# Three attention layers: head groups inside query chunks, one list of steps, and the value product whole between two score products

**Profile.** The page is one execution under the profiler, slowest core; times in us unless marked ns, Lnnn a source line. Parts: engine busy times, 40 slices in busy tenths (PEclk is TensorE's granted clock), DMA queues, the critical chain, the costliest instruction groups (busy, mean ns, idle before and its releaser), DMA issues. The chain is left out here.

```text
span 3159.4 us, 51808 instructions
## 1 busy us (share of the span) xinstructions
PE 2721.5 (86%) x18352; PEld 1309.7 (41%) x18352; DVE 2066.2 (65%) x4525; ACT 1344.9 (43%) x2598; POOL 236.5 (7%) x709
## 2 busy tenths in 40 slices
PE   7698989999999986999999998685689899788885
PEld 4244434345655652433333333433243444344334
DVE  5686766505455448987979893864766656666737
ACT  2175755541111111876768778101133333334441
POOL 0113132210000000000000000000010100101000
PEclk9597987659999995998989999886686957868888
DMA  7303030000000043003030000068311512411100
GB/s 238 51 2 42 2 42 2 2 18 1 1 1 14 1 138 49 2 2 41 2 42 2 2 2 1 14 190 205 83 45 41 92 32 50 81 34 49 36 28 27
DMA packets 73853, 134.67 MB, mean 43 GB/s; under 512 B 11384, under 2 KB 31096, under 8 KB 70008
## 3 DMA queue, kind: packets, MB, share of 16 engines
q1 hardware_dynamic: 73592, 131.34, 18.8%
HBM read 89.88 MB, written 40.37 MB: 41 GB/s over the span
## 5 line engine op out<-in xcount | busy, mean ns | idle before, releaser
L1100 ACT ACTIVATE PF<-PS 128x512 f32<-128x512 f32 (+3 forms) x2368 | 1220.3, 561 | 1094.1 <-PE PS L942 494.9
L1325 DVE TENSOR_REDUCE MP<-PS 128x2 f32<-128x1024 f32 x704 | 846.1, 1224 | 192.0 <-PE PS L899 183.9
L973 PE MATMUL PS<-PF,VG 128*32 128x256 f32 (+3 forms) x9728 | 812.1, 418 | 31.3 <-DVE OS L1349 29.1
L899 PE MATMUL PS<-KFR,QFR 48*128 48x512 f32 (+3 forms) x2304 | 630.3, 554 | 127.7 <-DVE MP L1313 45.8
L942 PE MATMUL PS<-QFR,KFR 50*128 50x512 f32 (+3 forms) x2304 | 546.9, 471 | 105.4 <-ACT PF L1100 101.8
L899 PEld LDWEIGHTS PS<-KFR,QFR 48*128 48x128 f32 x2304 | 246.4, 216 | 608.2 <-issue 315.8
L973 PEld LDWEIGHTS PS<-PF,VG 128*32 128x32 f32 x9728 | 211.1, 116 | 387.8 <-issue 163.1
L942 PEld LDWEIGHTS PS<-QFR,KFR 50*128 50x128 f32 x2304 | 249.4, 213 | 274.6 <-ACT PF L1100 238.9
L1313 DVE CUSTOM_DVE_ANT_0 JUNK<-PS,WC 128x512 bf16<-128x512 f32 (+3 forms) x384 | 207.3, 577 | 147.7 <-PE PS L899 109.3
L772 PE MATMUL PS<-WAR 128*128 128x512 f32 (+3 forms) x880 | 270.2, 440 | 16.8 <-DVE HT L1252 16.2
L706 POOL TENSOR_SCALAR_AFFINE_SELECT PF<-PF 128x128 f32<-128x128 f32 x512 | 146.2, 292 | 1254.0 <-ACT PF L1100 1246.4
(11 more groups left out here) (123 smaller groups left out, 1675.1 us busy)
## 6 DMA issues: line engine op xcount, KB each, us to landing
MASKS<-rope_scores SPq DMA_DIRECT2D x56, 256.0 KB, 3.1
WC<-rope_scores SPq DMA_DIRECT2D x56, 256.0 KB, 3.1
rope_scores<-HT SPq DMA_DIRECT2D x28, 256.0 KB, 2.4
QFR<-parts_a_q SPq DMA_DIRECT2D x18, 256.0 KB, 12.9
KFR<-parts_a_k SPq DMA_DIRECT2D x18, 256.0 KB, 14.6
QFR<-parts_b_q SPq DMA_DIRECT2D x18, 256.0 KB, 12.8
KFR<-parts_b_k SPq DMA_DIRECT2D x18, 256.0 KB, 14.5
QFR<-parts_c_q SPq DMA_DIRECT2D x18, 256.0 KB, 13.3
```

Source lines behind the costliest of these rows:

```text
L899: ins = mm(bank(slot + h, w), QS[rows, o + tb * P:o + (tb + 1) * P], KS[rows, o + s0:o + s0 + w], start=True, stop=True)
L973: ins = mm(PS[32 * j:32 * j + 2 * DH, 7 * CH + t0:7 * CH + t1], V, PT[:, u % SETS, j, t0:t1], start=first and step[2] == 0, stop=last, til ...
L1100: sc.activation(PT[:, u % SETS, j, off:CH], bank(4 + n % RING2, CH - off), ACT.Exp).then_inc(L.exp_done, 1)
L1325: ins = v.reduce_max(dst, src, AX.X)
```

**Starting point.**

| what | value |
|---|---|
| time, median of 3 | 3243.49 us (3212.18 to 3250.5) |
| the profiled execution | 3161.12 us, span 3159.4 us |
| TensorE busy (matmul) | 2721.5 us, 86% of the span |
| VectorE busy | 2066.2 us, 65% |
| ScalarE busy | 1344.9 us, 43% |
| GpSimd busy | 236.5 us, 7% |
| TensorE granted clock, mean | 0.836 |

**Task.**

```python
x = x + attn0(layernorm(x))   # scores * tril, then softmax over all 2048 keys
x = x + ffn(layernorm(x))     # silu(gate) * up
x = x + linear(layernorm(x))  # q * cumsum(k * v)
x = x + ffn(layernorm(x))
x = x + attn1(layernorm(x))   # differential attention, no mask
x = x + hyp(layernorm(x))
x = x + attn2(layernorm(x))   # causal, plus one rotary score shared by all heads
x = x + hyp(layernorm(x))
```

**Modification.** The loops change places: a cell is a chunk of queries with one group of heads, and cells run chunk by chunk. All keys of a layer stay resident, and queries come for each cell in a ring of three. The passes over groups become one list of steps, in which every step has a place counted in units. For each unit the order is max, score, pv, score, max, with the pv over all 512 queries at once in place of two halves. In the first layer the "e" and "m" units are gone: sums of the later values are multiplied by a triangular matrix and by ones ("suf"), and VectorE weights them with exp(-maximum) and adds them to the result. In the third layer TensorE multiplies the rotary scores in every unit; those of the max steps are made once for each chunk as "ar" steps and kept in SBUF, and the stage that computed and stored them is gone, as is the reloading. ScalarE copies the finished sum of a cell (OS) where VectorE did.

```diff
+SLOTS = 2
+QRING = 3
+VW = DH + 1
+CELL = "mspsm"
+CELL_FIRST = "mssmp"
+HALVES = CELL.count("p")
+LEAD = 3
+MTR_DUE, SUF_DUE, OTR_DUE = 1.6, 0.25, 3.5
...
+        self.cells = [(c, g) for c in range(NC) for g in range(NG)]
+        self.units, self.first, self.last = [], [], []
+        for n, (c, g) in enumerate(self.cells):
+            self.first.append(len(self.units))
             for sb in range(BPC * (c + 1) if causal else NB):
...
+        due = []
+        for n, (c, g) in enumerate(self.cells):
+            end = self.first[n] - LEAD
+            begin = self.first[n - 1] - LEAD if n else end
+            steps = []
+            if self.rope and g == 0:
+                steps += [("ar", tb, i) for tb in range(BPC * c, BPC * (c + 1)) for i in range(c + 1)]
+            steps += [("max", x) for x in self.cell_jobs[n]]
+            due += [(begin + (end - begin) * (x + 1) / len(steps), step) for x, step in enumerate(steps)]
+            due.append((end, ("neg", n)))
+            due.append((self.first[n] - MTR_DUE, ("mtr", n)))
+            if self.zeros:
+                due.append((self.last[n] - SUF_DUE, ("suf", n)))
+            due.append((self.last[n] + OTR_DUE, ("otr", n)))
+        due = [step for _, step in sorted(due, key=lambda x: x[0])], [at for at, _ in sorted(due, key=lambda x: x[0])]
+        self.steps, at = [], 0
         for u in range(self.n_unit + LAG):
...
+            k = u - LAG
+            order = CELL_FIRST if k > 0 and k in self.first else CELL
+            seen = {"m": 0, "s": 0, "p": 0}
+            for token in order:
                 if token == "m":
...
-KEPT = 16
-SLOTS = 2
-AR_RING = 5
-ROUND = "mspmsp"
...
+                for n in range(len(L.cells)):
+                    max_rows(L, n)
+                    if L.causal and n in (0, 2, 4):
+                        load_k(L, 1, n // 2 + 1)
+                    if n > 0 and n + 2 < len(L.cells):
+                        sp.wait_ge(L.score_ready, HG * (L.last[n - 1] + 1))
+                        settled("sp", sp)
+                        load_q(L, n + 2)
...
+            def attention(L):
+                chain = Count()
+                for u, (n, sb_, off) in enumerate(L.units):
+                    if L.zeros and u == L.first[n] and n % NG == 0:
+                        later_sums(n // NG, chain)
+                    if L.diagonal(u):
+                        for j in range(HG):
                             tile = PT[:, u % SETS, j, off:off + P]
...
+                            pool.wait_ge(L.exp_done, HG * u + j + 1)
                             g_.affine_select(out=tile, in_=tile, compare_op=ALU.is_ge, fill=0.0, base=0,
                                              pattern=[[1, P]], channel_multiplier=-1).then_inc(L.mask_done, 1)
...
-                if k == "ar":
-
-                    pe.wait_ge(L2.rope_in, (c + 1) * ROPE_DMAS)
-                    for tb, i, s0, w in L2.tiles:
-                        if tb // BPC != c:
-                            continue
-                        for x in range(s0, s0 + w, CH):
-                            b, width = d_bank(), min(CH, s0 + w - x)
-                            rope_product(bank(b, width), ROPE_Q, tb * P, P, ROPE_K, x, width).then_inc(d_ready, 1)
-                    for u in L2.added:
-                        if L2.units[u][1] == c:
-                            rope_product(bank(a_bank()), ROPE_K, L2.units[u][2] * P, P, ROPE_Q, c * CH, CH).then_inc(a_ready, 1)
                 if k in ("hyp", "hypout"):
...
+                    if step[0] == "ar":
+                        _, tb, i = step
+                        if i == 0 and tb % BPC == 0:
+                            pe.wait_ge(L.rope_in, (tb // BPC + 1) * ROPE_DMAS)
+                        w = min(CH, (tb + 1) * P - i * CH)
+                        rope_product(bank(slot, w), ROPE_Q, tb * P, P, ROPE_K, i * CH, w).then_inc(L.slot_ready, 1)
...
+                    if step[0] == "suf":
+                        c, g = L.cells[step[1]]
+                        if g == 0:
+                            pe.wait_ge(L.suffix_ready, BPC * (NC - 1) + (BPC - 1) * (c + 1))
+                        f = slice(g * HG * VW, (g + 1) * HG * VW)
+                        for i in range(BPC):
+                            b = BPC * c + i
+                            dst = bank(slot, HG * VW, i * HG * VW)
+                            ins = mm(dst, LATER[:], VX[:, b * HV + f.start:b * HV + f.stop], start=True, stop=b == NB - 1)
+                            if b < NB - 1:
+                                ins = mm(dst, ONE[:], FB[:, i, f] if i < BPC - 1 else FE[:, c, f], start=False, stop=True)
+                        ins.then_inc(L.slot_ready, 1)
...
+                        if L.rope:
                             for h in range(2):
...
+                                rope_product(bank(4 + (e + h) % RING2, CH - off), ROPE_K, sb_ * P, P, ROPE_Q, c * CH + off, CH - off,
...
-                        half = (CH - off) // ROUND.count("p")
-                        pieces = [(off + half * step[2], off + half * (step[2] + 1))]
-                        if kind != "s":
-                            pieces = [(i * P, (i + 1) * P) for i in range(BPC) if i * ROUND.count("p") // BPC == step[2]]
-                        for t0, t1 in pieces:
-                            for j in range(HG):
-                                i = t0 // P
-                                V = VG[:, sb_, j, :] if kind == "s" else (FG if kind == "e" else VG)[:, BPC * c + i, j, :]
-                                ins = mm(PS[32 * j:32 * j + 2 * DH, 7 * CH + t0:7 * CH + t1], V, PT[:, u % SETS, j, t0:t1],
-                                         start=first and step[2] == 0, stop=last, tile_position=(0, 32 * j), skip_group_check=True)
-                        if step[2] == ROUND.count("p") - 1:
+                        _, u, half = step
+                        n, sb_, off = L.units[u]
+                        c, g = L.cells[n]
+                        first, last = u == L.first[n], u == L.last[n]
+                        if half == 0:
+                            if first and n > 0:
+                                pe.wait_ge(L.out_saved, n)
+                            if L.diagonal(u):
+                                pe.wait_ge(L.mask_done, L.mask_no[u] + HG)
+                            else:
+                                pe.wait_ge(L.exp_done, HG * (u + 1))
+                        size = (CH - off) // HALVES
+                        t0 = off + half * size
+                        for j in range(HG):
+                            v0 = (sb_ * H + g * HG + j) * VW
+                            ins = mm(PS[32 * j:32 * j + 2 * DH, 7 * CH + t0:7 * CH + t0 + size], VX[:, v0:v0 + 2 * DH],
+                                     PT[:, u % SETS, j, t0:t0 + size], start=first and half == 0, stop=last, tile_position=(0, 32 * j),
+                                     skip_group_check=True)
+                        if half == HALVES - 1:
                             ins.then_inc(L.pv_done, 1)
...
+            def attention(L):
+                for step in L.steps:
+                    if step[0] == "score":
+                        _, u, r = step
+                        n, sb_, off = L.units[u]
+                        for j in (2 * r, 2 * r + 1):
+                            e = HG * u + j
+                            act.wait_ge(L.score_ready, e + 1)
+                            if j == 0 and u >= SETS:
+                                act.wait_ge(L.pv_done, u - SETS + 1)
+                            sc.activation(PT[:, u % SETS, j, off:CH], bank(4 + e % RING2, CH - off), ACT.Exp).then_inc(L.exp_done, 1)
+                        if L.zeros and u == L.first[n] and r == 0:
+                            act.wait_ge(L.neg_ready, n + 1)
+                            sc.activation(EM[:, n % 2], MX[:, n % 2], ACT.Exp, scale=-1.0).then_inc(L.weight_done, 1)
+                    if step[0] == "pv" and step[2] == HALVES - 1 and step[1] in L.last:
+                        n = L.last.index(step[1])
+                        act.wait_ge(L.pv_done, step[1] + 1)
+                        if n > 0:
+                            act.wait_ge(L.slot_ready, L.ring["otr", n - 1])
+                        sc.copy(OS[:], bank(7)).then_inc(L.out_saved, 1)
...
+                    if step[0] == "ar":
+                        _, tb, i = step
+                        at = L.rope_tile(tb, i)
+                        if at == 8:
+                            dve.wait_ge(x_out, 16 * NC)
+                        w = min(CH, (tb + 1) * P - i * CH)
+                        if (i + 1) * CH >= (tb + 1) * P:
+                            ins = v.tensor_tensor(AR[at][:, 0:w], bank(slot, w), MASK[:, CH - w:CH], ALU.add)
+                        else:
+                            ins = v.tensor_copy(AR[at][:, 0:w], bank(slot, w))
...
-                    if step[0] == "score" and step[1] in L.added:
-                        _, u, r = step
```

(175 more changed lines are left out.)

436 lines of the change are left out of this document (145 added, 291 removed).

**Outcome.** The edit saved 5.4% of the run time.

The kernel takes 3026.57 us (median of 4, 3017.41 to 3032.47) where it took 3227.84 (median of 4, 3187.76 to 3250.5): a ratio of 0.946, with a 95% interval of 0.938 to 0.953. Ratios here are taken over the fast executions of each kernel alone and medians over all of them, which is why the two medians by themselves would give 0.938. The forecast of 2910, range 2750 to 3110, had the direction and held the time, but the gain between the medians is 201 us and not 330.

What follows compares the result with a forecast made beforehand. TensorE was taken as busiest in the first and third attention at clock 0.75, VectorE's reductions as filling most of its time in the second; -100, -35 and -195 sum to -330 on 3243, so 2910 us, range 2750 to 3110.

Steps and rivals of the forecast that it cites:

- 512 more rope products cost 110 us at full clock: Third attention: TensorE's 512 added rope products take 200 us at clock 0.75, about 110 at full clock by the columns.
- a fuller TensorE would run at 0.93: Third attention: 680 us of TensorE work at full clock takes about 740 at 0.93, where the stage took 893.
- -195 with the tile stage: Third attention: VectorE's 256 additions give way to TensorE products, and the tile stage of about 50 us vanishes: -195 us.
- the ways to the other side: Third attention's clock falls to 0.70, blocked scores add 60 us in the second, the first gains nothing: about 3330 us.
- forecast -100: First attention: net about 45 us of TensorE, some 25 of waits at chunk boundaries, and some clock: -100 us.
- priced at 30 us by their columns: First attention: 256 suffix-product instructions of 68 columns, estimated at 30 us, replace the work on later values and masked tiles.
- forecast -35: Second attention: whole value products halve their instructions, but VectorE's maximum reductions, 627 of its 643 us, remain: -35 us.

**Why the prediction was right, and where its sum was wrong.**

**The main cause.** The gain comes in the main from VectorE's additions leaving the path of the third attention. The kernel before let VectorE add the rotary score to the scores of 16 of 40 units of the third attention; the change gives them to TensorE and drops the stage that made the tiles. With the additions put back into the changed kernel the third attention took 965 us and not 828, and the kernel 3174 and not 3027. That is more than the 136 us between the two traces. With neither additions nor products for these units, so that TensorE had the same work as with the additions, the stage took 743 us at a clock of 0.85: the additions cost 221 us, and less work for TensorE does not explain it. VectorE is not short of time there, 415 of 828 us busy after and 570 of 965 with the additions. The addition stood between the score product and the exponential: ScalarE waited 256 us for it in that run, in which it filled 166 us of VectorE's time, TensorE's score products then waited 166 us for ScalarE where they wait 6 after the change, and TensorE's clock fell from 0.90 to 0.73.

**Third attention: the mechanism was right, the sizes were off.** The forecast said that 512 more rope products cost 110 us at full clock and that a fuller TensorE would run at 0.93 where it had 0.75: -195 with the tile stage (893 to 740, and some 50 for the tile stage, would make 203). The clock was 0.90. The products cost 84 us, seen by leaving them out (743 us for the stage). The stage and its tiles gave 121. The failing step took TensorE's busy time for the length of the stage: 740 us forecast, 768 busy, but 828 long. Of the 60 us of gaps 39 are waits of the products for the maximum until VectorE frees one of their two slots, 46 times (in one stretch of 20 us four such waits of about 1 us each, TensorE busy for 15.6 at a clock of 0.75). The forecast had counted scores blocked behind full slots among the ways to the other side, in the second attention alone; it was the third that paid for it. With one of the two max steps of a unit moved between the two scores these waits came to 22 us, the clock was 0.95 and the stage 772 us.

**First attention: forecast -100, measured -52.** The new suffix products were priced at 30 us by their columns and take 57 of TensorE (248 instructions, 0.23 us of busy time each), so that the exchange saves 18 and not 45. The clock went from 0.75 to 0.78 only. That the removed units are what made the stage shorter is not shown: the kernel before without them was no quicker (637 against 625 us), in one execution at a clock of 0.60. The other changes of this stage, the order, the copy of OS by ScalarE and the resident keys, were not tried apart.

**Second attention: forecast -35, measured -19, and for another reason.** The forecast counted on the whole value product as a small help. It costs there. With the product in halves and a max step in front of each score the kernel takes 2950 us, 76 less, and the second attention 730 instead of 768. That max step alone, with the product whole, makes the second attention longer, 823, and the kernel 3038, so in this stage it is the whole product that costs. (In the third attention the step alone gave 56 us, 772 instead of 828, so the 42 that halves gave there need not be the product's.) In the kernel before, and with halves, VectorE's reductions for the maximum run without a gap and set the pace, 2.50 us for a unit before and 2.49 with halves. The whole product keeps TensorE from the next score for 1.06 us; VectorE then waits 0.24 us in each unit for the products that it reduces, ScalarE 0.34 for its scores, and a unit takes 2.60 us. With the max step between the two scores as well these waits are 0.48 and 0.58, and a unit takes 2.84. (ScalarE's wait alone does not tell the price: with halves it is 0.32 in a unit and costs nothing, as VectorE sets the pace.) What the stage gained all the same goes with the clock, 0.94 where it was 0.90: before, it fell to half at the changes of group and stayed there. An example of the kernel before, in stretches of 4 us (us; busy time of PE, PEld, DVE, ACT, POOL with instructions; granted clock; DMA share; GB/s):

```profile
1424.00:1428.00 4.00, 2.15 (x12) 1.09 (x12) 2.44 (x4) 2.09 (x4) 1.43 (x4) 1.00 0.76 113
1428.00:1432.00 4.00, 2.86 (x18) 1.04 (x18) 1.23 (x1) 3.34 (x7) 0.00 (x0) 0.71 1.06 121
1432.00:1436.00 4.00, 4.00 (x24) 1.15 (x24) 2.45 (x2) 1.83 (x4) 0.00 (x0) 0.50 0.98 113
...
1448.00:1452.00 4.00, 4.00 (x26) 1.28 (x24) 2.45 (x2) 2.17 (x4) 0.00 (x0) 0.50 0.87 98
1452.00:1456.00 4.00, 4.00 (x36) 1.30 (x34) 2.97 (x3) 2.38 (x5) 0.00 (x0) 0.80 0.03 6
```

TensorE was busy for 2.15 and 2.86 of 4 us around the copy of OS, the clock fell from 1.00 to 0.50, and then it worked without a gap at 0.50 for some 20 us. The Trainium skill, "TensorE: Matmul & The Clock Gate", section "What's actually happening", says that the gate follows how busy the engine has been recently; by that rule the trace agrees with the fall, but unbroken busy time did not bring the clock back at once. The clock was low for as long as the reload of the stacks ran (DMA share near 1), but the reload was not what held it down: at the last change of group, which reloads nothing, the same happened at a DMA share of 0.00, here in a stretch of 20 us:

```profile
1800.00:1820.00 20.00, 18.86 (x106) 6.51 (x104) 10.94 (x9) 11.04 (x21) 0.00 (x0) 0.54 0.00 1
```

There too TensorE worked from 1804 to 1824 us without a gap at 0.50. What brought the clock back is not shown.

**A term that was missing.** The new kernel makes each attention wait at its start for rows of ones that only the later head groups need: the lead-in grew by 20 us and the stretch ahead of the third attention by 29. With the wait put off, the kernel took 2994 us, 33 less; the time came back ahead of the third attention, and none in the first.

**The base.** The sum was drawn from an execution of 3161 us and taken off a median of 3243. Of the 201 us between the medians, 65 lie outside the two traces. Between the forecast of -330 and the 136 us of the traces, the third attention is short by 74, the first by 48, the second by 16, and the stretches between them, counted at nothing, took 56. The kernel before spread over 138 us (3159 to 3297) in all of its executions, the new one over 15 in four. The granted clock differs with them: the execution of 3159 us had a mean of 0.837, the one of 3297 us 0.787, and the four of the new kernel 0.888 to 0.895. Why the clock of the kernel before differs so much between executions is not shown.

**What to carry to other kernels.**

An operation between a product and the exponential that waits for it can cost more than its own length: here 166 us of additions cost 221 us of the stage, the same work on the busier TensorE 84, and the move gained 137. When a long product is put between two short ones that feed other engines, look whether the engine that sets the pace then has to wait; here half the instructions were worth less than the even spacing. In a change of many parts, undo each alone: here the whole value product lost time where it was meant to gain, and one part, the additions moved off the path, is worth as much as the whole difference between the two traces.

**What the runs showed of the hardware that was not expected.**

Work taken away from TensorE need not give back its busy time: with 512 rope products left out of the third attention TensorE was busy for 116 us less, but the stage was only 84 shorter, with more gaps and a granted clock of 0.85 instead of 0.90. And the clock need not return while TensorE is fully busy: 20 us at 0.50 with 4.00 of 4 us busy, in the rows above, with or without transfers beside it.
